# ScalarE copies each head's own output from PSUM; VectorE normalises 64 columns in one operation; lower parts move to GpSimd

**Trace summary.** How to read it: one execution, slowest core, us unless ns; L and a number is a source line. 1 busy time by engine, 2 the same in 40 slices (tenths; PEclk the granted TensorE clock), 3 DMA queues, 4 the chain that set the end, 5 groups by cost and what they waited for, 6 DMA issues and landing times.

```text
span 284.3 us, 5090 instructions
## 1 busy us (share of the span) xinstructions
PE 176.8 (62%) x1680; PEld 137.4 (48%) x1680; DVE 203.4 (72%) x649; ACT 127.6 (45%) x261; POOL 150.9 (53%) x203
## 2 busy tenths in 40 slices
PE   1348969779795796979665522003399999991000
PEld 1024637457563574757454411003299999980000
DVE  1336498998999989998989864843966777771382
ACT  3225665836465363746333201930146666550034
POOL 8036343633274752578345676889901453347382
PEclk9999577955559575555955555555569999996555
DMA  6368499857002590001000010113001111001744
GB/s 178 123 194 222 149 271 335 259 144 247 0 25 80 132 306 21 3 9 30 11 30 20 19 53 25 39 36 95 0 1 29 52 56 55 24 23 42 213 108 126
DMA packets 30249, 26.90 MB, mean 95 GB/s; under 512 B 2704, under 2 KB 26512, under 8 KB 30096
## 3 DMA queue, kind: packets, MB, share of 16 engines
q1 hardware_dynamic: 26160, 22.09, 26.5%
q0 software_dynamic: 1792, 3.44, 3.7%
q10 hardware_dynamic: 2272, 1.05, 1.3%
HBM read 16.84 MB, written 11.06 MB: 98 GB/s over the span
## 4 chain that ended last, share of the span: by engine, by line
DVE 32%; issue 21%; POOL 18%; PE 10%; DMA 8%; ACT 4%; SPq 3%; ACTq 1%; POOLq 0%; DVEq 0%
POOL returned L548 8%; POOL dispatched L500 7%; DVE oc L755 5%; DVE nmax L836 3%; DVE ret L900 3%; DVE vx_lo L729 2%; SPq L363 2%; DVE qx L736 2%; DMA y<-returned 2%; DVE x2a L877 2%; DVE qk_lo L722 1%; DMA qk_bias<-w_proj 1%; PE s_bank L969 1%; PE s_bank L975 1%; PE t_bank L995 1%
## 5 line engine op out<-in xcount | busy, mean ns | idle before, releaser
L320 POOL TENSOR_TENSOR p_lo<-p,p_hi 128x512 f16<-128x512 f32 x21 | 24.3, 1160 | 30.8 <-ACT p_hi L622 26.5
L548 POOL DMA_INDIRECT returned<-ye,ret x24 | 22.6, 940 | 34.1 <-DVE ye L909 28.9
L621 ACT ACTIVATE p<-t_bank 128x512 f32<-128x512 f32 x32 | 19.0, 592 | 38.3 <-PE t_bank L995 38.2
L755 DVE TENSOR_TENSOR oc<-o_bank,rden 32x64 f32<-32x64 f32 x128 | 28.0, 219 | 1.6
L990 PE MATMUL t_bank<-mT,aux 96*128 96x128 bf16 x128 | 18.2, 291 | 14.3 <-DVE mT L833 14.3
L836 DVE TENSOR_REDUCE nmax<-s_bank 128x8 f32<-128x512 f32 x32 | 21.8, 685 | 5.5 <-PE s_bank L975 5.0
L665 ACT ACTIVATE gate<-s_bank 128x320 f32<-128x320 f32 x32 | 14.0, 437 | 23.2 <-PE t_bank L1129 23.2
L919 DVE TENSOR_TENSOR h<-gate,t_bank 128x320 f32<-128x320 f32 x32 | 15.4, 483 | 12.6 <-ACT gate L665 12.6
L465 POOL TENSOR_SCALAR qx<-q,f32c 96x512 f16<-96x512 f16 x24 | 16.8, 707 | 12.7 <-DMA q<-qk_parts 12.5
L969 PE MATMUL s_bank<-half 32*128 32x512 bf16 x32 | 16.8, 525 | 9.7 <-DMA k<-qk_parts 7.6
L1012 PE MATMUL o_bank<-vx_hi,p_hi 128*128 128x66 f16 x128 | 21.5, 232 | 1.4 <-DVE p_lo L320 1.1
(11 more groups left out here) (153 smaller groups left out, 607.8 us busy)
## 6 DMA issues: line engine op xcount, KB each, us to landing
w_raw<-W SPq DMA_DIRECT2D x24, 256.0 KB, 5.3
qk_parts<-qk_hi SPq DMA_DIRECT2D x8, 256.0 KB, 2.2
returned<-zero SPq DMA_DIRECT2D x1, 2048.0 KB, 13.8
y<-returned SPq DMA_DIRECT2D x8, 256.0 KB, 4.5
q<-qk_parts SPq DMA_DIRECT2D x12, 128.0 KB, 2.8
k<-qk_parts SPq DMA_DIRECT2D x12, 128.0 KB, 2.9
dispatched<-c_disp SPq DMA_DIRECT2D x1, 1300.0 KB, 7.7
xe<-dispatched SPq DMA_DIRECT2D x8, 130.0 KB, 2.2
```

The source lines that it names most:

```text
L320: engine.tensor_tensor(p_lo[:, n % 2, :], p32[:, n % 2, :], p_hi[:, n % 2, :], ALU.subtract).then_inc(p_lo_done[n % 2], 1)
L548: gp.indirect_dma_start(back, bass.IndirectOffsetOnAxis(ap=ret[0:n, e % 4, j:j + 1], axis=0), ye[0:n, e % 2, j, :], None).then_inc(returne ...
L755: ins = ve.tensor_tensor(oc[lanes, u % 2, first:second + 1:second - first], num, rden[lanes, n % 2].unsqueeze(3).to_broadcast([QB, 2, NG, ...
```

**Old kernel.**

| what | before |
|---|---|
| median of 3 runs (lowest to highest) | 288.57 us (287.61 to 288.64) |
| the profiled execution: time, span | 286.11 us, 284.3 us |
| mean granted TensorE clock | 0.69 |
| busy: PE, VectorE, ScalarE, GpSimd | 176.8, 203.4, 127.6, 150.9 us |
| first and last output product | 34.2 and 162.1 us |

**Task.**

```python
x = L0_attn_x                                   # (4, 512, 128), f32
x = layernorm(x + attn(x))                      # 16 heads of 8, |i - j| <= 16, biases on q, k, v and out
x = layernorm(x + moe(x))                       # T = 2048 tokens, 8 experts, top 2, capacity 320
...
attn = softmax(where(band, q @ k.T / sqrt(8), -inf))
out  = (attn @ v) @ Wo + bo
...
y = sum over the two chosen experts of routing_w * (silu(d @ W1) * (d @ W2)) @ W3
```

**Change tried.** ScalarE copies, for each of the four heads of a group, the head's own 32 lanes with their 8 columns and the sum (9 columns, 2 blocks, 4 groups) from PSUM into `own`; VectorE reads `own` for the reciprocals and makes one product over all 128 lanes. PE waits for the copies before it fills the bank again, where it waited for the products. The columns of `vx` are ordered by block and head with a sum column in each (72 columns of output instead of 66). All lower parts of `p`, and of the merged output, are GpSimd's. The value bias is no longer added where the merged output is split: it is multiplied once by the output projection and added to the row bias, ahead of the steps.

```diff
+HC1 = HD + 1
-OC = 2 * HG * HD + 2
+OC = 2 * HG * HC1
-LOW_P_GP = [n for n in range(SPU * (NU - 1)) if n % SPU != 3]
+LOW_P_GP = list(range(SPU * NU))
...
# GpSimd
+            def merged_low(u):
+                gp.wait_ge(at_hi_done, u + 1)
+                if u >= 1:
+                    gp.wait_ge(spare_filled, count("WO", u - 1))
+                gp.tensor_tensor(at_lo[:], at[:], at_hi[:], ALU.subtract).then_inc(at_lo_done, 1)
...
-            gp.wait_ge(rows_in, 16)
+            gp.wait_ge(spare_free, count("BV", 0))
             add_bias(0)
...
                 if s - LAG_P in LOW_P_GP:
                     low_p(gp, s - LAG_P)
+                if s >= LAG_O + SPU and s % SPU == LAG_O % SPU and s <= LAG_O + SPU * NU:
+                    merged_low((s - LAG_O) // SPU - 1)
...
# ScalarE
-                act.activation(at_hi[:], at[:], ACT.Identity, bias=bias[:, 2:3]).then_inc(at_hi_done, 1)
+                act.activation(at_hi[:], at[:], ACT.Copy).then_inc(at_hi_done, 1)
+            def own_rows(n):
+                act.wait_ge(o_filled, n + 1)
+                if n >= 2:
+                    act.wait_ge(oc_done, n - 1)
+                o = o_bank[n % 2][:, 0:NG * OC].rearrange("p (g s h c) -> p s g h c", g=NG, s=2, h=HG)
+                for h in range(HG):
+                    lanes = slice(QB * h, QB * h + QB)
+                    act.activation(own[lanes, n % 2], o[lanes, :, :, h, :], ACT.Copy).then_inc(own_done, 1)
...
+            act.activation(value_bias[:], ident, ACT.Identity, scale=0.0, bias=bias[:, 2:3]).then_inc(value_bias_set, 1)
...
                     act.activation(p_hi[:, n % 2, :], t_bank[n % 2][:, :], ACT.Exp, scale=SCALE).then_inc(p_hi_done, 1)
+                if 0 <= s - LAG_O < SPU * NU:
+                    own_rows(s - LAG_O)
...
# VectorE
-                ve.wait_ge(o_filled, n + 1)
+                ve.wait_ge(own_done, HG * (n + 1))
-                ve.reciprocal(rden[:, n % 2], weighted(n)[:, :, 64:66].rearrange("p g s -> p s g")).then_inc(chain, 1)
+                ve.reciprocal(rden[:, n % 2], own[:, n % 2, :, :, HD]).then_inc(chain, 1)
...
-                for h in range(HG):
-                    lanes = slice(QB * h, QB * h + QB)
-                    num = weighted(n)[lanes, :, 0:64].rearrange("p g (s c) -> p s g c", s=2)[:, :, :, HD * h:HD * h + HD]
-                    ins = ve.tensor_tensor(oc[lanes, u % 2, first:second + 1:second - first], num,
-                                           rden[lanes, n % 2].unsqueeze(3).to_broadcast([QB, 2, NG, HD]), ALU.mult)
-                ins.then_inc(oc_done, 1)
+                ve.tensor_tensor(oc[:, u % 2, first:second + 1:second - first], own[:, n % 2, :, :, 0:HD],
+                                 rden[:, n % 2].unsqueeze(3).to_broadcast([P, 2, NG, HD]), ALU.mult).then_inc(oc_done, 1)
...
-            def merged_low(u):
-                ve.wait_ge(at_hi_done, u + 1)
-                if u >= 1:
-                    ve.wait_ge(spare_filled, count("WO", u - 1))
-                ve.scalar_tensor_tensor(out=at_lo[:], in0=at[:], scalar=bias[:, 2:3], in1=at_hi[:],
-                                        op0=ALU.add, op1=ALU.subtract).then_inc(at_lo_done, 1)
...
+            ve.wait_ge(spare_filled, count("BV", 0))
+            ve.wait_ge(rows_in, 16)
+            ve.tensor_tensor(rows[:, 0:D], mb(("BV", 0))[:, 0:D], rows[:, 0:D], ALU.add).then_inc(spare_free, 1)
...
# PE
                 if n >= 2:
-                    pe.wait_ge(oc_done, n - 1)
+                    pe.wait_ge(own_done, HG * (n - 1))
...
+            m = spare_bank(("BV", 0))
+            pe.wait_ge(value_bias_set, 1)
+            pe.matmul(m[:, 0:D], value_bias[:], w_proj_sb[:, 3 * D:4 * D], start=True, stop=True).then_inc(spare_filled, 1)
```

More of the change, by code:

```diff
@@ L124, in layer_kernel @@
     parts = nc.dram_tensor("qk_parts", [B, 2, NTERM, P, S], FP16).ap()
-    order = [("xT", 0), ("q", 0), ("k", 0)]
+    order = [("xT", 0), ("q", 0), ("k", 0), ("BV", 0)]
     for s in range(STEPS):
@@ L171, in layer_kernel @@
         qx = sb("qx", [KR, 2, NG, UB, HG * QB], FP16, actx)
-        vx_hi = sb("vx_hi", [P, 2, 4 * NG, OC], FP16, actx)
-        vx_lo = sb("vx_lo", [P, 2, 4 * NG, OC], FP16, actx)
+        vx_hi = sb("vx_hi", [P, 2, 4 * NG, 2, HG, HC1], FP16, actx)
+        vx_lo = sb("vx_lo", [P, 2, 4 * NG, 2, HG, HC1], FP16, actx)
         p32 = sb("p32", [P, 2, 512], F32, actx)
@@ L178, in layer_kernel @@
         at = sb("at", [P, UT], F32, actx)
+        own = sb("own", [P, 2, 2, NG, HC1], F32, actx)
         rden = sb("rden", [P, 2, 2, NG], F32, actx)
@@ L192, in layer_kernel @@
         rows = sb("rows", [P, D + E], F32, actx)
+        value_bias = sb("value_bias", [P, P], F32, actx)
         lg = sb("lg", [P, TR, E], F32, actx)
@@ L275, in layer_kernel @@
         p_lo_done = [sem("p_lo_even_done"), sem("p_lo_odd_done")]
-        o_filled, oc_done, at_done = map(sem, ("o_filled", "oc_done", "at_done"))
+        o_filled, own_done, oc_done, at_done = map(sem, ("o_filled", "own_done", "oc_done", "at_done"))
         at_hi_done, at_lo_done = sem("at_hi_done"), sem("at_lo_done")
-        bo_added = sem("bo_added")
+        bo_added, value_bias_set = sem("bo_added"), sem("value_bias_set")
         var_done, rstd_done, x2_done, x2b_done = map(sem, ("var_done", "rstd_done", "x2_done", "x2b_done"))
@@ L431, in _ @@
             gp.wait_ge(gp_chain, 1)
-            gp.memset(vx_hi[0:64, :, :, 64:65], 1.0).then_inc(zeroed, 1)
-            gp.memset(vx_hi[64:128, :, :, 65:66], 1.0).then_inc(zeroed, 1)
+            gp.memset(vx_hi[0:64, :, :, 0, :, HD], 1.0).then_inc(zeroed, 1)
+            gp.memset(vx_hi[64:128, :, :, 1, :, HD], 1.0).then_inc(zeroed, 1)
             gp.wait_ge(f32c_in, 16)
@@ L576, in prepare @@
                     act.wait_ge(zeroed, 19)
-                    v = mb((what, i))[:, :].rearrange("p (a c) -> p a c", c=32)
-                    act.activation(vx_hi[0:64, i % 2, :, 0:32], v[0:64], ACT.Copy).then_inc(vx_hi_done, 1)
-                    act.activation(vx_hi[64:128, i % 2, :, 32:64], v[64:128], ACT.Copy).then_inc(vx_hi_done, 1)
+                    v = mb((what, i))[:, :].rearrange("p (a h c) -> p a h c", h=HG, c=HD)
+                    act.activation(vx_hi[0:64, i % 2, :, 0, :, 0:HD], v[0:64], ACT.Copy).then_inc(vx_hi_done, 1)
+                    act.activation(vx_hi[64:128, i % 2, :, 1, :, 0:HD], v[64:128], ACT.Copy).then_inc(vx_hi_done, 1)
             def merged_high(u):
@@ L724, in prepare @@
                 if what == "V":
-                    v = mb((what, i))[:, :].rearrange("p (a c) -> p a c", c=32)
+                    v = mb((what, i))[:, :].rearrange("p (a h c) -> p a h c", h=HG, c=HD)
                     ve.wait_ge(vx_hi_done, 2 * i + 2)
                     for k in range(2):
-                        rows_, cols = slice(64 * k, 64 * k + 64), slice(32 * k, 32 * k + 32)
-                        ins = ve.tensor_tensor(vx_lo[rows_, i % 2, :, cols], v[rows_], vx_hi[rows_, i % 2, :, cols], ALU.subtract)
+                        lanes = slice(64 * k, 64 * k + 64)
+                        ins = ve.tensor_tensor(vx_lo[lanes, i % 2, :, k, :, 0:HD], v[lanes],
+                                               vx_hi[lanes, i % 2, :, k, :, 0:HD], ALU.subtract)
                     ins.then_inc(spare_free, 1)
@@ L736, in expand @@
                     ve.tensor_scalar(dst, src, small[0:KR, SM_ROW + h:SM_ROW + h + 1], None, ALU.mult).then_inc(qx_ve, 1)
-            def weighted(n):
-                return o_bank[n % 2][:, 0:NG * OC].rearrange("p (g c) -> p g c", g=NG)
             def reciprocals(n):
-                ve.wait_ge(o_filled, n + 1)
+                ve.wait_ge(own_done, HG * (n + 1))
                 steps[0] += 1
-                ve.reciprocal(rden[:, n % 2], weighted(n)[:, :, 64:66].rearrange("p g s -> p s g")).then_inc(chain, 1)
+                ve.reciprocal(rden[:, n % 2], own[:, n % 2, :, :, HD]).then_inc(chain, 1)
             def normalise(n):
@@ L762, in merge_heads @@
                 if u >= 1:
-                    ve.wait_ge(at_hi_done, u)
+                    ve.wait_ge(at_lo_done, u)
                 ve.transpose(at[:], oc[:, u % 2].rearrange("p b g c -> p (b g c)")).then_inc(at_done, 1)
-            def merged_low(u):
-                ve.wait_ge(at_hi_done, u + 1)
-                if u >= 1:
-                    ve.wait_ge(spare_filled, count("WO", u - 1))
-                ve.scalar_tensor_tensor(out=at_lo[:], in0=at[:], scalar=bias[:, 2:3], in1=at_hi[:],
-                                        op0=ALU.add, op1=ALU.subtract).then_inc(at_lo_done, 1)
             def route(i):
@@ L843, in _ @@
                         ve.tensor_tensor(nmax2[:, 1, :], nmax[:, u % 2, :], nmax2[:, 0, :], ALU.subtract).then_inc(nmax_split, 1)
-                if s >= LAG_O + SPU and s % SPU == LAG_O % SPU and s <= LAG_O + SPU * NU:
-                    merged_low((s - LAG_O) // SPU - 1)
                 for what, i in after_step(s - 1):
@@ L1010, in output @@
```

(2 more changed lines are left out.)

**After the run.** The kernel now needs 7.3% more time.

The median went from 288.09 us (287.54 to 288.64, 4 runs) to 309.1 us (307.98 to 310.02, 4 runs): ratio 1.0728, 95% interval 1.0673 to 1.0782, some 21 us slower. The profiled execution took 308.2 us, its span 306.3.

The account below looks back on a forecast made before the run. The prediction took PE, with the waits in order between PE, ScalarE and GpSimd, as the new limit after VectorE. It summed 288.6 - 11 (steps) + 3.5 (GpSimd's tail 3, start 0.5) to about 281 us, range 273 to 290.

Parts of the forecast that it names:

- the 34 us of work that were to come off VectorE: Attention steps: normalising products 21 us, merged lower part 5.9, 11 lower parts of p 7, out of about 128 us.
- I expect a step to fall from 4.0 to about 3.65 us: Attention steps: only part of the 34 us comes out, limited by PE and waits; some 11 us over 32 steps.
- the lower parts on GpSimd: End of the attention stage: about 6 us more GpSimd work among row sends, half into idle time, 3 us lost.
- The start: Ahead of the steps: the value bias folded into the row bias costs up to 0.5 us.
- The strongest way to the other side: Each step passes ScalarE, GpSimd, PE, ScalarE before VectorE; step stays near 4 us, total 293 us; slower given chance 0.17.

**Why the prediction was wrong.**

Forecast were 281 us (273 to 290) and faster; measured were 309.1, slower by 21 us.

The durations were right. A copy of 32x72 was estimated at 0.22 us and took 0.220, and VectorE had indeed been the busiest engine, 27.90 of 30 us between 110 and 140 us. Of the 34 us of work that were to come off VectorE 26.9 did: the normalising products fell from 28.0 to 9.6 us and the lower parts (5.8 and 7.1 us) left, 31.3 us together, but its other operations took 4.4 us more. The forecast of faster failed because work was moved by its duration, and not by what it waits for and what stands behind it.

**The step that failed: "I expect a step to fall from 4.0 to about 3.65 us", from adding the copies to ScalarE's busy time.** A step is one turn of the loop, with one output product. ScalarE had room for them (15.75 of 30 us). But its work in a step had not depended on that step's output product; with the copies placed right behind the exponentials, all that follows in its list does: the upper part of the merged output, V's upper parts, the expansions. ScalarE waited 45.0 us for output products, V's lower part came late, and PE, which needs V's bank for the next projection, waited there 12.9 us for V's lower part against 1.9 before. The steps took (185.9 - 35.5) / 32 = 4.7 us instead of (162.1 - 34.2) / 32 = 4.0. This is the main cause, and it is shown: with the copies moved behind those splits, and nothing else changed, the kernel took 290.96 us, 18 of the 21 us less, that wait fell to 1.4 us, and a step took (168.6 - 34.5) / 32 = 4.2 us. With one copy in place of four, 20.8 us less work in the same place, it still took 300.89 us, 8 us less: the load of the copies was not the main cause.

ScalarE works its list in order. The Trainium skill, in "PSUM — Partial Sum Buffer", section "Engine vs sequencer instructions", says that the queues of ScalarE, VectorE and GpSimd are strict FIFO. The trace agrees: V was ready at 108.85 us, and its split began at 111.44, behind the copies that waited until 110.02.

**The mechanism that was right and sized too small: the lower parts on GpSimd.** The forecast put some 6 us more of GpSimd's work among the row sends at the end of the stage and let half of it, 3 us, become a loss. Moved alone, in the kernel before, the lower parts of `p` and of the merged output cost 8.6 us (295.97 us against 287.38); with them back on VectorE the changed kernel fell from 309.1 to 301.1, and the one with the copies placed later from 290.96 to 283.53. Which of the two kinds of lower part costs how much no run took apart. In the kernel with this part alone, 4.2 us were lost by the last maxima (148.6 against 144.4 us), and 6.4 in the last steps (24.1 against 17.7 us); 1.5 of these 10.6 us came back after them, as the span grew by 9.1. The prediction counted 1.16 us for each product; what it left out is the place in GpSimd's list: the last lower part began 6.6 us after its upper part was done, behind index work and row sends. On VectorE it is shorter too, 0.65 us against 1.16. The Trainium skill, in "GPSIMD Engine Reference", section "Engine selection", calls elementwise operations with two inputs about twice as slow on GpSimd; here the ratio is 1.8.

**The start**, the value bias ahead of the steps, was forecast at up to 0.5 us; the first output product began at 35.5 instead of 34.2 us, 1.3 later. In the chain of waits of the changed kernel VectorE stands still there for the load of the row biases, which landed at 21.6 us, and its first maximum begins at 21.9 instead of 19.5. How much of the 1.3 us is the value bias stays open: with the copies placed later and the same start the product began at 34.5 us, only 0.3 later, and no run took the value bias out alone.

**The strongest way to the other side** was named, a longer way through ScalarE, GpSimd and PE in each step, but priced at 293 us: the step was thought to stay near 4 us at worst, as if only the copies' output had to wait, and not the splits behind them.

**What relieving VectorE was worth.** With the copies placed later and the lower parts on VectorE the kernel took 283.53 us, ratio 0.9849 to before: 4 us, where the forecast hoped for 11 in the steps. VectorE has 20.9 us less work there than before (182.5 us against 203.4), and a step takes (159.6 - 34.8) / 32 = 3.9 us instead of 4.0. The rest of the change, the wider output products and the value bias ahead of the steps, is in this kernel too, so it can't be what made the changed kernel slow. Why no more came is not settled: in that kernel no engine and no single wait dominates (VectorE works 24.14 of 30 us between 110 and 140 us, PE 25.17, ScalarE 20.76), and no run took one of them away. Putting VectorE's lower part and expansion ahead of its wait for the copies changed nothing (284.01 us).

**What to carry to other kernels.**

Before work is moved to an engine with free time, look in its ordered list at the place where it lands: what it will wait for there, and who waits for the instructions behind it. A wait that comes new into the middle of a list can delay all that follows, even if the work is small (0.22 us a copy, 18 us of the kernel here); put such work behind what others need, and price it by the other engines' waits and not by busy time. An engine whose list also holds row sends was a bad place for a link of the main chain here (8.6 us alone), though it was busy only 16.74 of 30 us between 110 and 140 us.

**What the runs showed of the hardware.**

A copy on ScalarE from PSUM of 32 lanes x 72 took 0.220 us, and one of 128 lanes x 72 took 0.230: the number of lanes hardly counted, so that splitting by lanes cost nearly four times the time (28.2 us against 7.4).

VectorE's product of 128x64, with both inputs in SBUF, had a median of 0.225 us in the changed kernel but took up to 1.386, with a mean of 0.315 between 50 and 180 us. Four of its 32 took over 0.24 us, and each of the four ended 0.08 to 0.10 us after an operation of GpSimd that also read SBUF (three lower parts, one expansion of queries). The longest ended at 143.27 us, and a lower part on GpSimd beside it ran from 142.00 to 143.17 us.

In the kernel before, whose products of 32x64 read PSUM, none took over 0.231 us. With the copies placed later and lower parts back on VectorE (283.53 us) none of the wide products took over 0.226, but with the copies placed later alone (290.96 us) one took 1.633. That the product waits for GpSimd's operation is how these rows read, and it is not shown: no run took GpSimd's operation away from beside it, and other products that ran beside one took 0.21 us.
